# A GRU's input products in one scheme for three gates: twenty-one chunk products per pair of steps in place of twenty-two

### What does this kernel compute?

```
for t in range(64):
    gi = x[:, t] @ W_ih + b_ih          # (128, 512) @ (512, 1536)
    gh = h @ W_hh + b_hh
    i_r, i_z, i_n = split(gi, 3);  h_r, h_z, h_n = split(gh, 3)
    r = sigmoid(i_r + h_r)
    z = sigmoid(i_z + h_z)
    n = tanh(i_n + r * h_n)
    h = (1 - z) * n + z * h
    out[:, t] = x[:, t] + h
```

### What was edited?

The input products of all three gates of a pair are now made by one scheme of 21 chunk products, each with a precombined left factor (a signed sum of x chunks, or a chunk itself) and a precombined right factor (a signed sum of chunks of W_ih). One bank (`ps_r1`) accumulates a chain of products, and its intermediate values are kept by ScalarE copies and added to or subtracted from other banks by VectorE. Of the 21, 10 are in the first window of a pair and 11 in the second, of which 5 belong to the next pair. The scheme starts with pair 2; pairs 0 and 1 use plain products, 24 chunk products each. Eighteen right factors are sums, formed by GpSimd at the start in two groups (`EARLY`, `LATE`) in the buffers of the raw weights, which are loaded a second and a third time for it, and then split into high and low parts by ScalarE and VectorE. GpSimd forms the sums of the next pair's x right after the low parts of the current pair's last group. One more bias row is spread by a matmul. `h` is one buffer in place of two.

The core of the diff (blank lines and removed functions, which the kernel above shows, left out):

```diff
+FACTOR = {19: PLAIN[GATE_Z, 0], 6: PLAIN[GATE_R, 1], 2: PLAIN[GATE_R, 2]}
+EARLY = (17, 10, 12, 15, 11, 21, 16, 1, 3)
+LATE = (4, 13, 14, 20, 7, 9, 8, 18, 5)
+FACTOR.update({n: 12 + i for i, n in enumerate(EARLY)})
+FACTOR.update(zip(LATE, (1, 2, 3, 4, 5, 6, 7, 8, 11)))
+LEFT = {2: 0, 3: 1, 6: 2, 21: 3, 11: 4, 16: 5, 1: 6, 20: 7, 4: 8, 12: 9, 15: 10, 19: 4, 5: 5, 8: 6, 18: 7}
+LEFT.update({10: LEFT[6], 13: LEFT[21], 17: LEFT[12], 14: LEFT[11], 7: LEFT[5], 9: LEFT[8]})
+SUM_19, SUM_5, SUM_11, SUM_16, SUM_1, SUM_20, SUM_4, SUM_2, SUM_3 = range(9)
+BIAS_R, BIAS_Z, BIAS_IN, BIAS_HN = range(4)
...
+            sp.dma_start(h[:, :], cond[:, :]).then_inc(cond_loaded, 16)
+            for at, over in zip(second_time, PH[2:]):
...
+                        sp.wait_ge(w_lo_ready[PF[n]], 1)
+                    for at in third_time:
+                        load_again(at)
             with sp.Fori(1, TURNS - 1) as turn:
                 for u in range(UNROLL):
...
+            def product(out, n, first=False, last=False, waits=False):
+                if waits and n in PF:
+                    pe.wait_ge(w_lo_ready[PF[n]], 1)
+                left, factor = LEFT[n], FACTOR[n]
+                return products(out, l_hi[:, left, :], l_lo[:, left, :], w_hi[:, factor, :], w_lo[:, factor, :], first, last)
...
+            def first_window(p, k, waits=False):
+                pe.wait_ge(chain_begun, p - 1)
+                pe.wait_ge(l_lo_ready[1], p - 1)
+                product(ps_r1, 16, waits=waits).then_inc(p16_done, 1)
+                product(ps_r0, 12, waits=waits)
+                product(ps_r0, 15, waits=waits)
+                pe.wait_ge(in_begun, 2 * p - 3)
+                product(ps_in, 11, waits=waits)
+                product(ps_in, 17, last=True, waits=waits)
+                pe.wait_ge(chain_16_kept, p - 1)
+                product(ps_r1, 1, waits=waits).then_inc(p1_done, 1)
+                pe.wait_ge(seed_z1_ready, p - 1)
+                product(ps_z1[k], 4, waits=waits)
+                product(ps_z1[k], 13, waits=waits)
+                product(ps_z0, 14, first=True, waits=waits)
+                product(ps_z0, 20, waits=waits).then_inc(first_inputs_done, 1)
+            def open_next(p, waits=False):
+                pe.wait_ge(l_lo_ready[0], p - 1)
+                product(ps_g, 3, first=True, waits=waits).then_inc(p3_done, 1)
+            def begin_next(p, waits=False):
+                pe.wait_ge(seed_r0_ready, p)
+                product(ps_r0, 2, waits=waits)
+                product(ps_r0, 6, waits=waits).then_inc(p26_done, 1)
+            def share_next(p, waits=False):
+                pe.wait_ge(p3_kept, p - 1)
+                product(ps_g, 10, waits=waits)
+                product(ps_g, 21, last=True, waits=waits).then_inc(g_done, 1)
+            def second_window(p, more=True, waits=False):
+                pe.wait_ge(chain_1_kept, p - 1)
+                pe.wait_ge(l_lo_ready[2], p - 1)
+                product(ps_r1, 5, waits=waits)
+                product(ps_r1, 19, waits=waits).then_inc(p519_done, 1)
+                pe.wait_ge(in_begun, 2 * p - 2)
                 if more:
...
+                    open_next(p + 1)
+                    begin_next(p + 1)
+                product(ps_in, 7, waits=waits)
+                product(ps_in, 9, last=True, waits=waits)
                 if more:
...
+                    share_next(p + 1)
+                pe.wait_ge(chain_519_kept, p - 1)
+                product(ps_r1, 8, waits=waits)
+                product(ps_r1, 18, waits=waits).then_inc(second_inputs_done, 1)
...
+            state_step(0, ps_r0, ps_z0, first_step=True)
+            plain(ps_z1[0], 1, GATE_Z)
+            pe.wait_ge(seed_in_ready, 1)
...
+            pe.wait_ge(seed_z0_ready, 1)
+            plain(ps_z0, 0, GATE_Z)
+            pe.wait_ge(seed_in_ready, 2)
+            plain(ps_in, 0, GATE_N).then_inc(first_inputs_done, 1)
             pe.wait_ge(bias_kept, 4)
...
+            pe.wait_ge(x1_lo_ready, 2)
+            plain(ps_z1[1], 1, GATE_Z)
+            state_step(2, ps_r0, ps_z0)
+            pe.wait_ge(seed_r1_ready, 1)
+            plain(ps_r1, 1, GATE_R)
+            pe.wait_ge(seed_in_ready, 3)
+            plain(ps_in, 1, GATE_N).then_inc(second_inputs_done, 1)
+            open_next(2, waits=True)
+            begin_next(2, waits=True)
+            share_next(2, waits=True)
+            state_step(3, ps_r1, ps_z1[1])
+            def pair(p, k, more=True, waits=False):
+                first_window(p, k, waits)
+                state_step(2 * p, ps_r0, ps_z0, z0_whole, p - 1)
+                second_window(p, more, waits)
+                state_step(2 * p + 1, ps_r1, ps_z1[k], z1_whole, p - 1)
...
+            def round_left(group, p, turn, k):
+                (sum_slots, sums_of), (x_slots, x_of) = left_parts(group, k)
+                act.wait_ge(x_loaded[2 * k], 16 * (turn + 1))
+                act.wait_ge(x_loaded[2 * k + 1], 16 * (turn + 1))
+                copy(l_hi[:, x_slots, :], x_of)
+                act.wait_ge(l_sum_ready[group], p - 1)
+                copy(l_hi[:, sum_slots, :], sums_of).then_inc(l_hi_ready[group], 1)
...
+            new_state(2)
+            act.wait_ge(bias_z_ready, 1)
+            seed(ps_z1[0], BIAS_Z, seed_z1_ready)
+            act.wait_ge(second_inputs_done, 2)
+            round_left(1, 2, 1, 0)
+            reset_gate(3, ps_r1)
+            for n in LATE[:4]:
+                round_piece(PF[n])
+            new_gate(3)
+            update_gate(3, ps_z1[1])
+            keep_chain_16(2, first=True)
+            new_state(3)
+            def first_step(p, turn, k, first=False, more=True):
+                t = 2 * p
+                act.wait_ge(p1_done, p - 1)
+                copy(chain_2, ps_r1[:, :]).then_inc(chain_1_kept, 1)
+                act.wait_ge(first_inputs_done, p + 1)
+                round_left(2, p, turn, k)
+                reset_gate(t, ps_r0)
+                if more:
+                    act.wait_ge(r_ready, t + 1)
+                    seed(ps_r0, BIAS_R, seed_r0_ready)
+                    round_left(0, p + 1, turn + k, 1 - k)
+                if first:
+                    for n in LATE[4:]:
+                        round_piece(PF[n])
+                new_gate(t)
+                update_gate(t, ps_z0)
+                act.wait_ge(p519_done, p - 1)
+                copy(chain_1, ps_r1[:, :]).then_inc(chain_519_kept, 1)
+                if more:
+                    keep_p3(p + 1)
...
+            def second_step(p, turn, k, more=True):
...
+                    seed(ps_z1[1 - k], BIAS_Z, seed_z1_ready)
+                    act.wait_ge(second_inputs_done, p + 1)
+                    round_left(1, p + 1, turn + k, 1 - k)
+                reset_gate(t, ps_r1)
+                new_gate(t)
                 if not more:
+                    act.wait_ge(z_sum_ready, t + 1)
                     for cols in halves:
...
+                        nc.scalar.activation(z_gate[:, cols], ps_z1[k][:, cols], ACT.Sigmoid).then_inc(z_ready, 1)
                     return
...
+            def low_left(group, p, k):
+                (sum_slots, sums_of), (x_slots, x_of) = left_parts(group, k)
+                pool.wait_ge(l_hi_ready[group], p - 1)
+                low_part(l_lo[:, sum_slots, :], sums_of, l_hi[:, sum_slots, :])
+                low_part(l_lo[:, x_slots, :], x_of, l_hi[:, x_slots, :]).then_inc(l_lo_ready[group], 1)
+            def sums_of_first_group(p, turn, k):
+                x0, x1 = 2 * C * k, 2 * C * k + C
+                pool.wait_ge(x_loaded[2 * k], 16 * (turn + 1))
+                tt(sums[:, SUM_2, :], x_chunks[:, x0 + 2, :], x_chunks[:, x0, :], sub).then_inc(sum_2_begun, 1)
                 pool.wait_ge(x_loaded[2 * k + 1], 16 * (turn + 1))
...
+            def sums_of_other_groups(p, k):
+                x0, x1 = 2 * C * k, 2 * C * k + C
+                pool.wait_ge(l_sum_ready[0], p - 1)
+                tt(sums[:, SUM_16, :], x_chunks[:, x1 + 2, :], sums[:, SUM_2, :], sub).then_inc(sum_16_ready, 1)
+                tt(sums[:, SUM_20, :], sums[:, SUM_3, :], x_chunks[:, x0 + 3, :], add)
+                pool.wait_ge(sum_16_ready, p - 1)
+                tt(sums[:, SUM_1, :], sums[:, SUM_16, :], sums[:, SUM_3, :], add).then_inc(sum_1_ready, 1)
+                tt(sums[:, SUM_5:SUM_11 + 1, :], x_chunks[:, x0 + 1:x0 + 3, :], x_chunks[:, x1 + 1:x1 + 3, :], sub
+                   ).then_inc(l_sum_ready[1], 1)
+                pool.wait_ge(sum_1_ready, p - 1)
+                tt(sums[:, SUM_19, :], sums[:, SUM_1, :], x_chunks[:, x1, :], sub).then_inc(l_sum_ready[2], 1)
             nc.gpsimd.memset(bias_raw, 0.0).then_inc(rows_blank, 1)
             nc.gpsimd.memset(pick[:, :, :].bitcast(f32), 0.0).then_inc(pick_blank, 1)
             pool.wait_ge(pick_blank, 1)
...
+            factor(16, r[2], n_[3], sub)
+            tt(z[3], n_[3], z[3], sub).then_inc(part_sum_ready, 1)
```

(221 more changed lines are left out.)

465 lines of the change are left out of this document (202 added, 263 removed).

### What did one profiled run look like?

How to read it: one execution, slowest core, us unless ns; L and a number is a source line. 1 busy time by engine, 2 the same in 40 slices (tenths; PEclk the granted TensorE clock), 3 DMA queues, 4 the chain that set the end, 5 groups by cost and what they waited for, 6 DMA issues and landing times.

```text
span 1055.7 us, 13183 instructions
## 1 busy us (share of the span) xinstructions
PE 1041.9 (99%) x4442; PEld 834.6 (79%) x4442; DVE 567.8 (54%) x1263; ACT 487.1 (46%) x1100; POOL 269.1 (25%) x271
## 2 busy tenths in 40 slices
PE   9899999999999999999999999999999999999997
PEld 6678888888888888888888888888888888888885
DVE  6855454454554554554554645545545546455454
ACT  7454344454444553444544445534445444445342
POOL 2432312322223323123222133231233221332310
PEclk9999999999999999999999999999999999999999
DMA  8010100101101101001011011011011010110100
GB/s 300 20 41 20 41 31 29 40 22 38 40 20 40 40 20 40 34 25 40 29 31 40 20 40 40 20 40 37 22 40 32 27 40 20 40 40 20 40 30 21
DMA packets 22341, 40.82 MB, mean 39 GB/s; under 512 B 2349, under 2 KB 2605, under 8 KB 22329
## 3 DMA queue, kind: packets, MB, share of 16 engines
q1 hardware_dynamic: 22184, 40.40, 11.5%
q10 hardware_dynamic: 144, 0.26, 0.1%
HBM read 23.88 MB, written 16.78 MB: 39 GB/s over the span
## 4 chain that ended last, share of the span: by engine, by line
PE 93%; DVE 2%; DMA 1%; ACT 1%; SPq 1%; issue 1%; POOL 0%; DVEq 0%; ACTq 0%; POOLq 0%
PE ps_a L260 24%; PE ps_hn L260 16%; PE ps_in L260 16%; PE ps_c L260 12%; PE ps_b L260 12%; PE ps_d L260 8%; PE ps_f L260 4%; DMA raw<-w_ih 1%; ACT hT L427 1%; DMA raw<-w_hh 1%; DVE raw L643 0%; DVE scratch L716 0%; SPq L215 0%; DVE wr_lo L640 0%; SPq L222 0%
## 5 line engine op out<-in xcount | busy, mean ns | idle before, releaser
L564 POOL TENSOR_TENSOR x_lo<-x_raw,x_hi 128x512 fp32r<-128x512 f32 x64 | 84.7, 1323 | 456.6 <-ACT x_hi L427 456.6
L694 DVE TENSOR_TENSOR scratch<-scratch,ps_hn 128x512 f32<-128x512 f32 x64 | 43.9, 686 | 290.5 <-PE ps_hn L260 289.7
L427 ACT ACTIVATE hT<-hT_blocks 32x128 f32<-32x128 f32 x441 | 135.4, 307 | 60.1 <-DVE hT_blocks L647 55.7
L564 POOL TENSOR_TENSOR s_lo<-s_raw,s_hi 128x512 fp32r<-128x512 f32 x62 | 91.5, 1476 | 224.2 <-ACT s_hi L427 224.2
L655 DVE COPY hT<-hT_blocks 32x128 f32<-32x128 f32 x567 | 123.2, 217 | 8.9
L260 PE MATMUL ps_in<-wn_hi,x_hi 128*128 128x512 f32 x256 | 101.4, 396 | 0.8 <-ACT ps_in L427 0.8
L260 PE MATMUL ps_hn<-wh_hi,hT_lo 128*128 128x512 f32 x256 | 101.3, 396 | 0.0
L260 PE MATMUL ps_in<-wn_hi,x_lo 128*128 128x512 f32 x256 | 101.3, 396 | 0.0
L260 PE MATMUL ps_in<-wn_lo,x_hi 128*128 128x512 f32 x256 | 101.3, 396 | 0.0
L260 PE MATMUL ps_hn<-wh_hi,hT_hi 128*128 128x512 f32 x256 | 101.3, 396 | 0.0
L260 PE MATMUL ps_hn<-wh_lo,hT_hi 128*128 128x512 f32 x256 | 101.3, 396 | 0.0
(11 more groups left out here) (138 smaller groups left out, 2412.5 us busy)
## 6 DMA issues: line engine op xcount, KB each, us to landing
x_raw<-x_t SPq DMA_DIRECT2D x63, 256.0 KB, 2.7
out_t<-out_both SPq DMA_DIRECT2D x63, 256.0 KB, 2.0
raw<-w_ih SPq DMA_DIRECT2D x4, 512.0 KB, 6.3
raw<-w_ih SPq DMA_DIRECT2D x4, 256.0 KB, 4.6
scratch<-w_hh SPq DMA_DIRECT2D x2, 512.0 KB, 8.5
raw<-w_hh SPq DMA_DIRECT2D x2, 512.0 KB, 6.4
out_both<-w_hh SPq DMA_DIRECT2D x1, 512.0 KB, 9.5
s_raw<-w_hh SPq DMA_DIRECT2D x1, 512.0 KB, 9.9
```

What stands on the lines that cost most here:

```text
L427: return nc.scalar.activation(to, what, ACT.Copy)
L564: return tt(to, what, hi.bitcast(f32), sub)
L694: tt(r_ghn, r_gate, ps_hn[:, :], mult).then_inc(r_ghn_ready, 1)
```

### How fast was the old version?

| what | before |
|---|---|
| time, median of 3 runs | 1056.18 us (1056.0 to 1057.85) |
| profiled execution | 1057.88 us, span 1055.7 us |
| PE (TensorE matmul) | 1041.9 us busy, 99%, 4442 matmuls |
| DVE (VectorE) | 567.8 us busy, 54% |
| ACT (ScalarE) | 487.1 us busy, 46% |
| POOL (GpSimd) | 269.1 us busy, 25% |
| granted TensorE clock, mean | 0.998 |
| chain that ended last | PE 93%, DVE 2%, DMA 1%, ACT 1% |

### What was predicted before the run?

TensorE was taken to bound the kernel, with no idle time between matmuls. From 1056.2 us, 19.4 us for removed matmuls came off and 4 us of start stalls were added: 1040.8 us, range 1036.5 to 1050.

### Did it help?

Change in run time: -0.51%.

| what | before | after |
|---|---|---|
| time, median | 1056.18 us | 1051.45 us (1049.82 to 1052.89) |
| ratio, 95% interval | | 0.9949 [0.9934, 0.9964] |
| span of the profiled execution | 1055.7 us | 1048.0 us |
| TensorE busy, matmuls | 1041.9 us, 4442 | 1025.7 us, 4359 |
| TensorE idle in the span | 13.8 us | 22.3 us |

The kernel is faster by 0.5%, a third of what was forecast. The profiled execution is the fastest of the five (1049.82 us, mean granted clock 0.995); the other four have 0.990 to 0.993.

What follows compares the result with a forecast made beforehand.

Steps and rivals of the forecast that it cites:

- Matmuls removed, 19.4 us: On TensorE, 83 fewer matmuls in all at 0.233 us each save 19.4 us, giving 1036.8 us if nothing new waits.
- No new wait in the steady pairs: In steady pairs, the first window stays 7.0 us, the second shrinks from 8.4 to 7.7, and no new wait is expected.
- The feared 0.5 us in each of 60 windows: Window handoffs exceed about 0.7 us of slack, adding 30 us in total, giving 1071 us; chance of slower overall 0.08.
- ScalarE's wait for the sums of x ahead of the reset gate of step 3: At the start, ScalarE waits there for GpSimd's sums of x; part of the 4 us of stalls, no size of its own.
- Stalls of 4 us at the start: At the start, GpSimd's weight work, ScalarE's wait and the factors' splits cost 4 us, mostly around step 3 and pair 2.
- GpSimd's 32 us: At the start, GpSimd's 23 weight operations of 1.4 us each take about 32 us, begun at about 28 us.

### Why was the prediction wrong?

**Main cause of the outcome.** The change takes 83 matmuls out and wins them in full, 19.4 us, but pays about 14.7 us of it back (1036.8 to the measured 1051.45). In the profiled executions it is 11.7 us, 8.5 of them more idle time of TensorE and 3.2 more busy time, and nearly all of it falls in the first 120 us. 13.5 of the 14.7 us are GpSimd's 23 operations of 128x512 on the weights: with these made on 8 columns, and everything else in place, the kernel took 1037.9 us. They hold up VectorE's instructions, and in the changed kernel that is the way that shows: TensorE's two longest gaps, 3.41 and 5.58 us, both end with the state's low parts behind VectorE's held block copies.

The length of GpSimd's chain is a second limit behind the first. With the sums of x made late again, but without the wide instructions, the kernel took 1040.9 us (sums there at 78.4 us) and 1044.3 (at 81.2). An estimate of 78.0 us for full operations with nothing in their way puts the lateness at about 3 us, so that the hold makes up the other 10 or so of the 13.5, by subtraction (7.1 at the least, with the later wait). The lower clock of TensorE behind its gaps is in this figure: TensorE was busy 1025.7 us in the change and 1023.3 in the run with small sums, 2.4 us more for the same matmuls.

**Matmuls removed, 19.4 us: right.** A steady pair takes 31.50 us and took 32.20, three matmuls of 0.233 us less.

**No new wait in the steady pairs: right.** TensorE was busy 31.50 of 31.50 us in a pair, at a granted clock of 1.00, although VectorE's busy time in it rose from about 17 to 20.3 us. The path from the update gate's sum to the new state still fits the shortest window of 7.0 us, with 0.36 us to spare for all of the low parts. The feared 0.5 us in each of 60 windows did not come.

**ScalarE's wait for the sums of x ahead of the reset gate of step 3: named, but not what cost the time.** In the changed kernel this wait does not occur. The sums are there at 84.46 us, and ScalarE, itself behind the held copies, reads them at 84.85 without a pause. It showed only where the copies were short: 8.67 us with GpSimd's work in quarters, 4.02 and 6.83 us with small sums made late. That the forecast put the stalls around step 3 came out by luck, for another reason: the gap of 5.58 us stands ahead of that step, but behind the copies of step 2.

**Stalls of 4 us at the start: the step that failed.** This term measured about 14.7 us. It was a guess that no row carried. It took GpSimd's 32 us as time that others wait for at its end, and had no price for VectorE instructions that run beside it and get longer. In the changed kernel the nine block copies on the path of the state took 9.90 us at step 2 and 5.33 at step 0, in place of 2.06, and TensorE stood 5.58 and 3.41 us behind them. Two-operand instructions on the same path were held as well: three of 0.69 us in the state update of step 0 took 1.61 to 1.67 us each. With the same sums in instructions of 128 columns the copies of step 2 took 3.54 us, 0.40 each beside 0.46: a copy waits out the one GpSimd instruction that runs, then goes. At step 2 not all of this counted, as ScalarE's own seven moves began late, behind a copy of a new product (`ps_g`) that it had waited 5.21 us for, and ended at 78.44 us; a gap of 1.10 us stayed there with small sums. The third gap, 2.45 us, has another cause: ScalarE rounded the last factors behind its wait for the next pair's sums of x, and with the order swapped the gap was 0.43 us.

**What the trace of before could have told.** It had the first sign of it at its start: a two-operand VectorE instruction that took 0.69 us elsewhere took 1.66 us at 33.98, beside a GpSimd operation of 1.73 us. The rows of its timeline are

```profile
33.35 1.73 POOL L564 TENSOR_TENSOR s_lo<-s_raw,s_hi 128x512 fp32r<-128x512 f32 x1
...
33.98 1.66 DVE L716 TENSOR_TENSOR scratch<-scratch 128x512 f32<-128x512 f32 x1
```

In the steady windows of before GpSimd was idle while the copies ran, so nothing was held; the question to ask of 23 new GpSimd instructions was which VectorE instructions they would run beside.

**Moving the sums is no way out by itself.** With GpSimd made to wait until the copies were done, and the sums of x formed early, the kernel took 1053.0 us. The copies were at 2.06 us, but the splits of the weights, two SBUF operands each, took 5.78 us for four beside GpSimd and 2.50 with it idle. The gates stood behind them, and TensorE waited 4.32 and 2.77 us in new places. It also waited 4.44 us where it had waited 2.45: there TensorE came 2.7 us earlier, and the splits it needs did not, as ScalarE had stood for the load and the sums of x.

### What carries over to other kernels?

Before moving work to GpSimd, list the VectorE instructions that will run beside it; a short one on the critical path that needs what GpSimd holds is priced at the length of GpSimd's instruction, not at its own, and nine in a row can pay it nine times. A wait that a trace does not show may stand right behind the one that it does: the late sums came to light only when the copies were short. Count a gap of TensorE with the slower matmuls behind it, and price one-time preparation from rows as carefully as the loop: here a gain of 0.70 us for each of 30 pairs was in large part spent on a preparation done once. Narrower GpSimd instructions shorten the hold but lengthen GpSimd's own chain, so check who waits for its end before cutting them.

### What was not expected of the hardware?

- Beside splits the hold goes both ways: in the kernel with the sums kept off the copies, while both engines had two-operand work, GpSimd's operations of 1.26 us were spaced 1.74 us apart and VectorE's of 0.63 us came to 5.78 us for four. Beside the short copies GpSimd lost nothing: its five operations took 6.29 us, 1.26 each, while each copy took 1.23.
- After TensorE had stood for 3.4 and 5.6 us its granted clock was 0.66 and 0.65 in the following stretches, with matmuls 0.43 us apart; twelve matmuls took 5.15 us behind the longer gap and 2.80 elsewhere. The length of a gap alone does not decide this: the first matmul took 0.47 us behind a gap of 2.45 us in the change, and 0.69 behind one of 2.09 us with small sums.
